# Places of an expert without a gap between the halves, and down projections in pairs of blocks

### Which function is being tuned?

```python
_, ids = jax.lax.top_k(bias_gate, TOPK)                       # TOPK = 2 of 7
masked = masked.at[jnp.arange(N)[:, None], ids].set(sel_logits)
probs = jax.nn.softmax(masked, axis=-1)
u = jnp.einsum('nh,ehi->eni', xt, Wup) + bup[:, None, :]      # 2048 x 2048 for each expert
g = jax.nn.silu(jnp.einsum('eni,eij->enj', u, Wgate) + bgate[:, None, :]) * u
eo = jnp.einsum('enj,ejh->enh', g, Wdown) + bdown[:, None, :]
out = jnp.einsum('ne,enh->nh', probs, eo)
```

### Which lines change?

A token's place within its expert now counts over all 1024 tokens. The place is then permuted: blocks 0, 2, 4, 6 of 128 places lie in the first half and blocks 1, 3, 5, 7 in the second, so that the taken places are the first of each half as before. The rank matmuls, the numbers for the registers and the indices follow (some more small VectorE operations). In down, two blocks of places run together: for each of the 16 steps a matmul of one block and a matmul of the other, into two PSUM banks; the pairs are (0, 7), (4, 3), (1, 6), (5, 2), and three pairs of banks take turns, four of which are those of the projections.

```diff
-            rc[:, 56 + tc * 7 + e] = e * 1024 + (tc // 4) * 512
-    for e in range(NE):
-        rc[:, 112 + 0:112 + 4] = 128.0 * np.arange(4)
+            rc[:, 56 + tc * 7 + e] = e * 1024
+    for j in range(8):
+        rc[:, 132 + j] = 128.0 * (2 * (j % 4) + j // 4)
...
+    PAIRS = [(0, 7), (4, 3), (1, 6), (5, 2)]
...
+        def token_pair(e, n, pair, banks, ready=None):
+            P = [begin(bank, ("dn", e, n, i)) for i, bank in zip(pair, banks)]
+            for kc in range(16):
+                if ready is not None:
+                    ready(kc)
+                w = slab_ready(("dn", e, n, kc // 4))[:, (kc % 4) * 512:(kc % 4 + 1) * 512]
+                m = [t.matmul(P[k][:, 0:512].shape_from_register(shapes[2 + i]),
+                              X[:, kc * 1024 + i * 128:kc * 1024 + (i + 1) * 128],
+                              w.shape_from_register(shapes[2 + i]), start=(kc == 0), stop=(kc == 15))
+                     for k, i in enumerate(pair)]
+            for k in range(2):
+                m[k].then_inc(full[banks[k]], 1)
+            for q in range(4):
+                slab_last["dn", e, n, q] = ("dn", e, n, pair[1])
...
         DB = ["PA0", "PA1", "PC"]
+        PAIR_BANKS = [("PA0", "PA1"), ("U0", "U1"), ("U2", "U3")]
...
             for n in range(4):
-                for i, (h, b) in enumerate(BLK):
-                    token_rows(("dn", e, n, i), DB[turn_db % 3],
-                               lambda kc: X[:, kc * 1024 + i * 128:kc * 1024 + (i + 1) * 128],
-                               lambda q: ("dn", e, n, q), g_ready if n == 0 and i == 0 else None,
-                               shapes[2 + i])
+                for p, pair in enumerate(PAIRS):
+                    token_pair(e, n, pair, PAIR_BANKS[turn_db % 3], g_ready if n == 0 and p == 0 else None)
                     turn_db += 1
-                    if e < NE - 1 and i % 2 == 1:
-                        gather_T(e + 1, n * 4 + i // 2)
+                    if e < NE - 1:
+                        gather_T(e + 1, n * 4 + p)
...
-        v.tensor_copy(idx[:, :], rv[:, 72:88]).then_inc(v_rt, 1)
+        v.tensor_copy(idxb[0][:, :], rv[:, 72:88]).then_inc(v_rt, 1)
+        v.wait_ge(v_rt, 24)
+        v.tensor_scalar(idxb[1][:, :], idxb[0][:, :], 0x80, 2, ALU.bitwise_and, ALU.logical_shift_left).then_inc(v_rt, 1)
+        v.tensor_scalar(idxb[2][:, :], idxb[0][:, :], 1, 0x180, ALU.logical_shift_right, ALU.bitwise_and).then_inc(v_rt, 1)
+        v.wait_ge(v_rt, 26)
+        v.tensor_tensor(idxb[1][:, :], idxb[1][:, :], idxb[2][:, :], ALU.bitwise_or).then_inc(v_rt, 1)
+        v.wait_ge(v_rt, 27)
+        v.scalar_tensor_tensor(idx[:, :], idxb[0][:, :], 0x1C7F, idxb[1][:, :], ALU.bitwise_and, ALU.bitwise_or
+                               ).then_inc(v_rt, 1)
...
             for n in range(4):
-                for i in range(8):
+                for j, i in enumerate(itertools.chain(*PAIRS)):
                     P = wait_full(v, ("dn", e, n, i))
```

More of the change, by code:

```diff
@@ L51, in _route_consts @@
 def _route_consts():
-    rc = np.zeros((128, 132), np.float32)
+    rc = np.zeros((128, 140), np.float32)
     for tc in range(8):
@@ L141, in build_nc @@
     gbB = sb("gbB", [128, 56], F32)
-    rc = sb("rc", [128, 132], F32)
+    rc = sb("rc", [128, 140], F32)
     tri = sb("tri", [128, 128], BF16)
@@ L146, in build_nc @@
     tabL = sb("tabL", [56, 128], F32)
-    nF = sb("nF", [1, 112], F32)
+    nF = sb("nF", [1, 152], F32)
     wrS = sb("wrS", [128, 112], BF16)
@@ L198, in build_nc @@
     idx = sb("idx", [128, 16], I32)
+    idxb = [sb(f"idxb{i}", [128, 16], I32) for i in range(3)]
     nI = sb("nI", [1, 84], I32)
@@ L310, in build_nc @@
         in_slot[i] = key
-    BLK = [(h, b) for h in range(2) for b in range(4)]
+    PAIRS = [(0, 7), (4, 3), (1, 6), (5, 2)]
     consts = [(kdP, kdP_hh), (kdO, kdO_hh), (bdv, bdv_hh), (ident_f, ident_f_h), (onesb, onesb_h),
@@ L591, in tensor_program @@
                 t.matmul(PC[:, 0:56], tri[:, :], sel[:, :], start=True, stop=False, skip_group_check=True)
[L592 to L600, removed]
+                for d in range(1, 8):
+                    t.matmul(PC[:, d * 7:56], ones[:, :], sel[:, 0:(8 - d) * 7], start=False, stop=(d == 7),
+                             skip_group_check=True)
+                for d in range(8):
+                    m = t.matmul(PC[:, 64:71], ones[:, :], sel[:, d * 7:(d + 1) * 7], start=(d == 0), stop=(d == 7))
                 m.then_inc(full["PC"], 1)
             if mc == 5:
-                t.wait_ge(v_rt, 32)
+                t.wait_ge(v_rt, 38)
                 for pa in range(2):
@@ L623, in load_counts @@
             if e == 0:
-                t.wait_ge(v_rt, 29)
+                t.wait_ge(v_rt, 35)
             t.load(regs, nI[0:1, 12 * e:12 * e + 12])
@@ L910, in vector_program @@
         v.tensor_tensor(RK, PC[:, 0:56], base, ALU.add).then_inc(v_rt, 1)
-        v.tensor_copy(nF[0:1, 84:98], PC[0:1, 64:78]).then_inc(freed["PC"], 1)
+        v.tensor_copy(nF[0:1, 84:91], PC[0:1, 64:71]).then_inc(freed["PC"], 1)
         v.wait_ge(v_rt, 19)
@@ L921, in vector_program @@
+        v.wait_ge(v_rt, 27)
+        v.scalar_tensor_tensor(idx[:, :], idxb[0][:, :], 0x1C7F, idxb[1][:, :], ALU.bitwise_and, ALU.bitwise_or
+                               ).then_inc(v_rt, 1)
         nE = nF[0:1, 0:84].rearrange("o (e c) -> o e c", c=12)
+        nC = nF[0:1, 96:152].rearrange("o (e c) -> o e c", c=8)
+        nT = nF[0:1, 84:91].unsqueeze(2).broadcast_to([1, 7, 8])
+        first = rc[0:1, 132:140].unsqueeze(1).broadcast_to([1, 7, 8])
         wait_freed(v, "rank")
         v.wait_ge(tab_clear, 2)
-        v.tensor_scalar(nE[:, :, 0:2], nF[0:1, 84:98].rearrange("o (h e) -> o e h", e=7), 1.0, None,
-                        ALU.max).then_inc(v_rt, 1)
@@ L926, in vector_program @@
[L926 to L930, removed]
-        v.tensor_scalar(nE[:, :, 2:10], nE[:, :, 2:10], 511.0, 1.0, ALU.mult, ALU.add).then_inc(v_rt, 1)
-        v.wait_ge(v_rt, 28)
+        v.tensor_tensor(nC, nT, first, ALU.subtract).then_inc(v_rt, 1)
@@ new lines, in vector_program @@
+        v.tensor_tensor(nE[:, :, 2:10], nT, first, ALU.is_gt).then_inc(v_rt, 1)
+        v.wait_ge(v_rt, 30)
+        v.tensor_scalar(nC, nC, 0.0, 128.0, ALU.max, ALU.min).then_inc(v_rt, 1)
+        v.tensor_scalar(nE[:, :, 2:10], nE[:, :, 2:10], 511.0, 1.0, ALU.mult, ALU.add).then_inc(v_rt, 1)
+        v.wait_ge(v_rt, 32)
+        v.reduce_sum(nE[:, :, 0:2], nF[0:1, 96:152].rearrange("o (e h c) -> o e h c", h=2, c=4), axis=X).then_inc(v_rt, 1)
+        v.wait_ge(v_rt, 33)
+        v.tensor_scalar(nE[:, :, 0:2], nE[:, :, 0:2], 1.0, None, ALU.max).then_inc(v_rt, 1)
@@ L933, in vector_program @@
+        v.wait_ge(v_rt, 34)
         v.tensor_copy(nI[0:1, :], nF[0:1, 0:84]).then_inc(v_rt, 1)
@@ L936, in vector_program @@
         v.tensor_tensor(per_expert(TA), per_expert(O2), per_token(8), ALU.mult).then_inc(v_rt, 1)
-        v.wait_ge(v_rt, 31)
+        v.wait_ge(v_rt, 37)
         v.tensor_tensor(PRB, PRB, TA, ALU.add).then_inc(v_rt, 1)
@@ L966, in vector_program @@
                     v.tensor_copy(eoS[i][:, :], P[:, 0:512]).then_inc(freed[use["dn", e, n, i][0]], 1)
-                    if e == NE - 1 and n == 0 and i == 7:
+                    if e == NE - 1 and n == 0 and j == 7:
                         v.memset(bsd2, 0.0).then_inc(bsd_done, 1)
@@ L975, in vector_program @@
                                         ).then_inc(bsd_done, 1)
-                    if e < NE - 1 and i % 2 == 1:
-                        j = n * 4 + i // 2
-                        chunk_T(("xgT", e + 1, j), U, j % 2, j // 2)
+                    if e < NE - 1 and j % 2 == 1:
+                        k = n * 4 + j // 2
+                        chunk_T(("xgT", e + 1, k), U, k % 2, k // 2)
         for j, (n, tc) in enumerate(itertools.product(range(4), range(8))):
@@ L1130, in scatters @@
         def scatters(e, n):
-            for i in range(8):
+            for i in itertools.chain(*PAIRS):
                 wait_freed(g, ("dn", e, n, i))
@@ L1161, in gpsimd_program @@
             if j == 10:
-                g.wait_ge(v_rt, 24)
+                g.wait_ge(v_rt, 28)
                 g.wait_ge(tab_zero, 16)
```

### Where does the old version spend its time?

One profiled execution on the slowest core, in us unless ns is written; L12 is line 12 of the kernel. 1 busy time (PEld: TensorE's weight loads), 2 busy tenths in 40 slices (PEclk: granted clock), 3 DMA queues, 4 the chain that ended last, 5 costly groups with the idle time before them and its releaser, 6 DMA issues.

```text
span 2725.8 us, 51078 instructions; the slowest of 8 cores (2679.6 to 2725.8 us)
## 1 busy us (share of the span) xinstructions
PE 2449.8 (90%) x18488; PEld 1447.1 (53%) x18509; DVE 698.9 (26%) x1132; ACT 526.2 (19%) x605; POOL 560.9 (21%) x798
## 2 busy tenths in 40 slices
PE   4999999999999979999996594799876999998999
PEld 2454444444444444447854464469555589585433
DVE  4341023323332422010131230231221312303255
ACT  3341111111221031112202203104013023031000
POOL 0000100000100002102144143251341341422400
PEclk8999999999999989999996585589986789999999
DMA  8654643431845277547859969969779789689898
GB/s 196 155 113 76 106 67 66 70 73 17 147 104 134 56 214 79 109 72 129 147 111 155 168 114 166 153 119 173 143 158 170 136 152 178 139 152 168 155 278 253
DMA packets 126153, 366.03 MB, mean 134 GB/s; under 512 B 33119, under 2 KB 33743, under 8 KB 121834
## 3 DMA queue, kind: packets, MB, share of 16 engines
q0 software_dynamic: 98096, 285.43, 61.2%
q1 hardware_dynamic: 27836, 77.34, 8.7%
HBM read 605.90 MB, written 79.73 MB: 252 GB/s over the span
## 4 chain that ended last, share of the span: by engine, by line
PE 78%; DMA 16%; issue 2%; SPq 2%; DVE 1%; ACT 1%; POOL 0%; DVEq 0%; ACTq 0%; POOLq 0%
PE PA L393 18%; PE PD L378 10%; PE PE L378 10%; PE PC L393 7%; PE PD L393 6%; PE PE L411 6%; PE PD L411 6%; PE PE L393 6%; DMA slot<-i_wdn 4%; DMA slot<-i_wgt 4%; PE PT L404 3%; DMA slot<-i_wup 3%; DMA ep<-eo_d 2%; SPq L1204 1%; PE PC L491 1%
## 5 line engine op out<-in xcount | busy, mean ns | idle before, releaser
L393 PE MATMUL PA<-slot,R 128*128 128x0 bf16 (+1 forms) x2272 | 383.6, 288 | 15.3 <-DMA slot<-i_wdn 9.6
L378 PE MATMUL PD<-R,slot 128*128 128x0 bf16 (+1 forms) x3232 | 307.9, 258 | 78.3 <-DMA slot<-i_wgt 32.5
L378 PE MATMUL PE<-R,slot 128*128 128x0 bf16 (+1 forms) x3232 | 306.1, 258 | 51.1 <-DMA slot<-i_wgt 31.2
L378 PEld LDWEIGHTS PD<-R,slot 128*128 128x128 bf16 x3232 | 239.8, 106 | 132.1 <-issue 80.4
L1133 POOL DMA_INDIRECT eo_d<-eoS,dstI x224 | 220.1, 983 | 375.6 <-DVE eoS L966 343.7
L378 PEld LDWEIGHTS PE<-R,slot 128*128 128x128 bf16 x3232 | 237.0, 106 | 109.2 <-issue 60.5
L393 PEld LDWEIGHTS PA<-slot,R 128*128 128x128 bf16 x2272 | 190.0, 100 | 190.4 <-issue 60.9
L960 DVE TENSOR_TENSOR R<-R 128x1024 bf16<-128x1024 bf16 x112 | 77.5, 692 | 621.3 <-ACT R L996 621.3
L393 PE MATMUL PC<-slot,R 128*128 128x0 bf16 (+1 forms) x1104 | 198.7, 296 | 23.9 <-DVE yb L991 10.5
L996 ACT ACTIVATE R<-PD,bupP 128x1024 bf16<-128x1024 f32 x56 | 62.4, 1114 | 686.4 <-PE PD L378 686.3
L966 DVE COPY eoS<-PA 128x512 f32<-128x512 f32 x150 | 102.2, 689 | 268.2 <-PE PA L393 268.2
(11 more groups left out here) (243 smaller groups left out, 2738.9 us busy)
## 6 DMA issues: line engine op xcount, KB each, us to landing
slot<-i_wdn POOLq DMA_DIRECT2D x92, 512.0 KB, 16.5
slot<-i_wup POOLq DMA_DIRECT2D x90, 512.0 KB, 12.2
slot<-i_wgt POOLq DMA_DIRECT2D x88, 512.0 KB, 24.3
ep<-eo_d SPq DMA_DIRECT2D x64, 256.0 KB, 8.9
ring<-i_wgt POOLq DMA_DIRECT2D x24, 512.0 KB, 25.4
ring<-i_wup POOLq DMA_DIRECT2D x22, 512.0 KB, 14.2
ring<-i_wdn POOLq DMA_DIRECT2D x20, 512.0 KB, 20.9
R<-i_xp SPq DMA_DIRECT2D x8, 1024.0 KB, 13.1
```

Source lines behind the costliest of these rows:

```text
L378: m = t.matmul(dst, w[:, kc * 128:(kc + 1) * 128], mov, start=(kc == 0), stop=(kc == 15))
L393: m = t.matmul(dst, stat(kc), w, start=(kc == 0), stop=(kc == 15 and bias is None))
```

### How fast was the old version?

| | before |
|---|---|
| median of 3 runs | 2734.62 us (2731.44 to 2912.82) |
| profiled execution, its time | 2727.38 us |
| its span on the slowest core | 2725.8 us |
| PE, busy | 2449.8 us (90%) |
| PEld (weight loads, beside PE) | 1447.1 us (53%) |
| VectorE / ScalarE / GpSimd, busy | 698.9 / 526.2 / 560.9 us |
| chain that ended last | PE 78%, DMA 16% |
| HBM read | 605.90 MB |

### What was expected?

TensorE was taken to bound the experts' down stages, DMA the projections. A quarter falling from 20.89 to about 16.7 us gave 115 us over 28 quarters, less some 20 for loading: 2640 us, range 2570 to 2700.

### Faster or slower?

Change in run time: -3.7%.

The changed kernel is faster: the ratio of its time to that of the kernel before is 0.9634, 95% interval 0.9583 to 0.9684, or some 100 us of 2731.44. (The median of its five executions, 2687.13 us, is higher than this ratio says, because it counts executions in which the cores of a die showed a lower granted clock; the ratio leaves those out on both sides.)

A forecast was written before the change was run, and what follows sets the result against it.

The forecast's parts named there:

- TensorE sets the end of the down stages, DMA that of the projections: Experts' down: PE busy 49.58 of 50 us, DMA share 0.66; up and gate: DMA share 1.04, PE busy 32.81.
- One full block less, 3.45 us a quarter: Experts' down: without the gap three full blocks instead of four, removing 3.45 us a quarter.
- the average of 293 tokens an expert: Routing, 2 of 7 experts, 1024 tokens: about 293 places an expert, hence three full blocks without the gap.
- The saving on the empty blocks: Experts' down: three of five empty blocks alternate with full ones, hiding part of their weight loads; 4 us instead of 4.8.
- The 4.8 us for four of them: Quarter of a down stage before the change: four empty blocks take 4.8 us, found by subtraction.
- 4 us for five: Quarter of a down stage after the change: all five empty blocks together taken as 4 us.
- 4 us a quarter: Experts' down: a quarter falls from 20.89 to about 16.7 us, 4 us less; 28 quarters give 115 us.
- The 20 us that the prediction took off for slower loading: Some 20 us off the gain: shorter down stages have less time to load their 18 or so slabs.
- The way to the other side: Down: slabs freed only at a quarter's end land too late, gain becomes waits, alternating loads cost more; 2745 us.

### Why the prediction came out right, partly for wrong reasons

The main cause of the gain: in the kernel before, a semaphore wait stood ahead of every matmul of a block, and for empty blocks (without a token, one column a matmul) these waits set the pace where they didn't follow right behind a full one: 129 ns from matmul to matmul, 2.08 us for a block that does next to no work. The pairs have one wait for two matmuls and put up to four empty blocks of a quarter beside a full one, where they cost 0.38 us each. Shown by taking the parts alone: the pairs without the new places gave 0.9717 of the time before (interval 0.9646 to 0.9787), the whole change 0.9634 (0.9583 to 0.9684), the new places without pairs 2742 us against 2745 to 2762 us of the kernel before. And removing three of four waits in the old kernel, with nothing else changed, gave 2661.66 and 2682.49 us against the same 2745 to 2762, and brought the matmuls of empty blocks to 25 ns apart.

The Trainium skill, TensorE: Matmul & The Clock Gate, section "Wait — 56ns, not 53.3ns?", says that matmuls never start less than about 25 ns apart, however short they are. The 25 ns with fewer waits agree with it. The Trainium skill, Advanced Engine Details and Errata, section "Network/Comms", puts reading a semaphore from a sequencer at 50 to 100 ns. A wait lengthens a step here by 104 ns with one matmul behind it (129 less 25) and by 78 with two (128 less twice 25): just above that range and within it. That the reading is what takes the time no run shows.

Point by point:

- TensorE sets the end of the down stages, DMA that of the projections: right for the kernel before. Six down stages went from 564.7 to 456.1 us, the six stretches of projections from 562.9 to 570.8 us. In the changed kernel the short down stages are no longer TensorE's alone: in that of expert 3 it is busy 62.56 of 73.40 us.
- "One full block less, 3.45 us a quarter" (a quarter of the output columns of a down stage) was the step that failed, twice. First, it took the average of 293 tokens an expert for every expert. The quarters of the changed kernel at full clock on the slowest core take 20.3 us in expert 0, 17.2 us in expert 5 and 15.4 us in expert 3: five, four and three full blocks. Expert 5 lost no block at all and still fell from 21.5 to 17.2 us; experts 1, 2 and 4, with few tokens, had two full blocks to begin with. Second, a block that goes isn't 3.45 us saved: it becomes an empty one. Without pairs that one cost 2.1 us, and a full block behind a run of such empty ones took 4.67 us instead of 3.62 as the granted clock fell; the new places alone saved next to nothing. With pairs a block less is worth 1.8 us a quarter in expert 3 (17.2 us with four full blocks, 15.4 with three), 3.0 in expert 0 (23.3 us with six, 20.3 with five), and next to nothing in experts 1 and 2, where one of two goes (16.9 us to 16.6 and 16.9).
- The saving on the empty blocks was the term sized too small, and for a wrong reason. The 4.8 us for four of them were read as a price of which little goes (4 us for five), because a part of their weight loads hides beside a full block. The change took most of it away: four empty blocks beside full ones cost four times 0.38 us, and with the weight loads as they were and three of four waits gone, empty blocks got about as cheap without a full one beside them (25 ns a matmul, 0.4 us a block). The timeline of the kernel before had shown equal blocks of 0.55 and 2.08 us side by side; both can't be the cost of the work.
- The sum came out right by luck, two errors that cancel: 4 us a quarter were forecast for one block and a bit, and the mean quarter of the slowest core fell from 21.06 to 17.01 us, 113 us over 28 quarters, mostly by cheaper empty blocks (with pairs and the old places it was 17.87).
- The 20 us that the prediction took off for slower loading: the span fell by 106.3 us, so about 7 us less than the quarters say. The DMA share of a down stage rose from 0.69 to 0.94. Loads do hold the down stages up, by themselves or by the scatters that they delay: with half of each expert slab loaded, the six took 431.3 us instead of 456.1. How much of that the kernel before paid too no run shows.
- The way to the other side (slabs that land too late turn the gain into waits) didn't come about. Scatters that land late are another cost of the DMA: on core 0 VectorE waits 58.8 us for them, and half the loads brought that to 7.5 us.

### What carries over to other kernels?

A wait that is long satisfied isn't free: where matmuls are shorter than the pace of the instructions between them (129 ns a step here), wait once per loaded tile instead of once per matmul, or put the short work beside long work. When the same block takes 0.55 us in one place and 2.08 in another, look at what stands between its instructions before taking the larger figure as the price of the work. And before counting a saving per expert, read each expert's own rows: an average of tokens fits none of them.

### What did the runs show of the hardware that was not expected?

- A satisfied semaphore wait ahead of each one-column matmul spaces the matmuls 129 ns apart on TensorE; with a wait ahead of every fourth only, they start 25 ns apart. With one wait ahead of two matmuls a step still takes 128 ns (32 matmuls in 2.05 us).
- Less work can cost clock. With the new places alone, where an expert with few tokens has one full block in a quarter instead of two, TensorE's granted clock in its down stage fell from 0.76 to 0.61 of full speed, that is, more of the stage at 1.2 instead of 2.4 GHz. The spacing of the empty matmuls is not needed for it: with three of four waits removed, the same step took it from 0.80 to 0.63.
- On the slowest core VectorE sits idle for about 4 us at a time (53.0 us in 13 times), mostly in the down stages of experts with few tokens, with TensorE stalled in part of the same time and no releaser in the records. In the kernel before, core 7 has no such wait ahead of these copies out of PSUM. In the changed kernel all four cores of its die have it (53.0 to 61.3 us), none of the other die, and halving the loads doesn't remove it (58.6 us in 14 times). Its cause stays open. The down stages of the three experts with two full blocks or fewer take 227.4 us on core 7 and 208.6 us on core 0, of 45.2 us between the ends of the two cores; that the idle stretches make this difference is not shown.
